# A six-layer transformer kernel on eight cores: idle matmuls in TensorE's gaps, one load queue, and another written-out order of the two tiles

## What was changed

The line numbers here are those of the two files.

1. **Idle matmuls.** VectorE sets `idle` to zero first of all. TensorE waits for it, then runs WARM = 14 matmuls of 512 columns on it, before its merged order begins. A new stream `f` (`idling`) yields single matmuls of 256 columns into a part of PSUM that is unused at that point; `UNUSED[i]` names the bank, and is set after some twenty steps of a tile (two of them shown below). TENSOR holds 104 letters `f`: 33 ahead of the first mixture step (eleven of them right behind x0T of tile 0), none from there until tile 1's mixture 0 is done, 70 between that and x6T of tile 1, and one ahead of the last step.
2. **Loads.** All on SyncE's queue, in the order head, first part of `watt`, rest of head, context, mask, then as before; the wait for the first load (L377) is gone, and ScalarE issues none.
3. **Order.** All four strings are new; the steps are the same and keep their order within each stream. On TensorE tile 0's first mixture step now stands behind at0 of tile 1's mha 0 (before: behind x2T of tile 1). Tile 1's first mixture step stands behind the 15th up of tile 0's (before: behind the 8th up and 5th down). Tile 0's whole mha 1 and the first step of its mha 2 stand within tile 1's mixture 0 (before: up to the half of mha 1's transposes). Behind tile 1's mixture 0, tile 1's mha 1 is mixed with the rest of tile 0's mha 2, tile 1's mha 2 with six ups and five downs of tile 0's mixture 1, and behind x6T of tile 1 there are two ups and three downs of tile 0 and all 16 steps of tile 1 (before: three ups or four and five to six downs of tile 0, and those 16).

```diff
@@ -42,6 +42,7 @@
+WARM = 14
@@ -100,19 +101,21 @@
-    "000c1d00cd10c0d0101ww010000101110www1010110w01w10wwwg10011000010100010001100h0100010010011000011110110000111110110110111"
-    "11111011000101010010110101100111001111101g0000001001h10110101110111010110101")
+    "0fffffffffff010dcff0fff0c1d0cf0100ffffd1ffff01fff0w00wf01ff011f1f0wwww00ww010ww011010g1000100000100011001000010000100010"
+    "0101000h1111101101101111011110010111011011111010fffff0f1fff10100f10fff111fffff10fff01ffffffffffffffffff1fff1fff10ffffff0"
+    "0g111100fffffffffffff1fff10000f00f0f101h101111011110111110f1")
 SCALAR = (
-    "0c0d10c0d01w0w010110010101w01g1g010001001whw01001w00w0h1110001110011011011w1100110100w011100111001w1101g00001h01g110h110"
-    "1101")
+    "0dc010c00d100w1w011000010w1g00g1001001w0100100w0100010h11h10101011110011011101001w11001w1w0101w1100g110w0110g010h11011h0"
+    "1111")
 VECTOR = (
-    "00w0c0dc1d100101ww00110010101wwg0g100101001101000h0101h0100101001011101011101111010010100111010011001011001g1010g1g0gg10"
-    "gg0h1hhgh1h1hghghgh01h001h010101101101011010101")
+    "00w0c01c1d00d101ww00100100w010g0g10010110000w01001001101h00h10110101011011110101110101011010010100100110ggg10g11g0g1g01g"
+    "10g1gg1000h1h0h1h0h1hh0h1h0hh110111011101110101")
 POOL = (
-    "cwwwwwdwwwwwwwwwwwwwwwd0www0w0ww0w10wcw01ww0w10w1w1w111ww00101w1ww01")
+    "cwwwwwdwwwwwwwwwwwwwwwwww0w00w0ww0w0ww0w0w1c11w111110dww0w0www1w1101")
 TABLE = ["natural_log_exp_and_others"]
+UNUSED = [None] * TILES
@@ -373,9 +376,11 @@
             sp.dma_start(head[:, 0:H_FIRST], t["head"][:, 0:H_FIRST]).then_inc(head_in, 16)
+            at = slice(W_PARTS[0], W_PARTS[1])
+            sp.dma_start(watt[:, at], t["watt"][:, at]).then_inc(watt_in[0], 16)
             sp.dma_start(head[:, H_FIRST:N_HEAD], t["head"][:, H_FIRST:N_HEAD]).then_inc(head2_in, 16)
-            sp.wait_ge(head_in, 16)
             sp.dma_start(cs[:].rearrange("p t d -> p (t d)"), t["ctx"]).then_inc(ctx_in, 16)
+            sp.dma_start(kmask8[:], t["mask"]).then_inc(mask_in, 16)
             for n in (1, 2):
@@ -403,6 +408,13 @@
+            def idling():
+
+                while True:
+                    i = 0 if UNUSED[0] else 1
+                    mm(at_bank(UNUSED[i], i, TWO, TWO), idle[:, 0:P], idle[:, 0:TWO], start=True, stop=True)
+                    yield
+
             def project(out, name, src):
@@ -421,6 +433,7 @@
                     transpose(at_bank("x", i), xs[:, i]).then_inc(*pe_did[i].done("x2T"))
+                    UNUSED[i] = "a"
                     yield
...
@@ -573,6 +598,7 @@
                     pe.wait_ge(*dve_w.after("b2x"))
+                UNUSED[i] = None
                 for kind, n in downs_of_mixture(f):
@@ -635,6 +661,8 @@
                         last.then_inc(*pe_did[i].done(f"1.down{n}"))
+                    if (kind, n) == ("down", (PAIRS0, E)[f] - 1):
+                        UNUSED[i] = "a"
                     yield
@@ -671,7 +699,10 @@
-            merge(pe, {"0": tile(0), "1": tile(1), "c": context(0), "d": context(1), "g": gating(0), "h": gating(1), "w": shared()}, TENSOR)
+            pe.wait_ge(idle_filled, 1)
+            for _ in range(WARM):
+                mm(at_bank("b", 0, 0, BANK), idle[:, 0:P], idle[:], start=True, stop=True)
+            merge(pe, {"0": tile(0), "1": tile(1), "c": context(0), "d": context(1), "g": gating(0), "h": gating(1), "w": shared(), "f": idling()}, TENSOR)
@@ -830,10 +861,7 @@
-            at = slice(W_PARTS[0], W_PARTS[1])
-            act.dma_start(watt[:, at], t["watt"][:, at]).then_inc(watt_in[0], 16)
             nc.scalar.preload_act_table_set("natural_log_exp_and_others")
-            act.dma_start(kmask8[:], t["mask"]).then_inc(mask_in, 16)
             merge(act, {"0": tile(0), "1": tile(1), "c": context(0), "d": context(1), "g": gating(0), "h": gating(1), "w": shared()}, SCALAR)
@@ -1134,6 +1162,8 @@
+            v.memset(idle[:], 0.0).then_inc(idle_filled, 1)
+
             dve.wait_ge(watt_in[0], 16)
```

More of the change, by code:

```diff
@@ L139, in merge @@
     for name in streams:
-        assert next(streams[name], "ended") == "ended", name
+        assert name == "f" or next(streams[name], "ended") == "ended", name
 def y_home(f, e):
@@ L298, in build @@
         wmix32_in = [sem(f"wmix32_in{n}") for n in loads]
-        filled, rotated, masked, rows_done = sem("filled"), sem("rotated"), sem("masked"), sem("rows_done")
+        filled, rotated, masked, idle_filled = sem("filled"), sem("rotated"), sem("masked"), sem("idle_filled")
         hi_by_pool = Signal(sem("wmix_hi_by_pool"), parts0)
@@ L435, in single @@
                 last.then_inc(*pe_did[i].done(f"v{a}"))
+                UNUSED[i] = "b" if a and i else None
                 yield
@@ L443, in single @@
                 last.then_inc(*pe_did[i].done(f"s{a}"))
+                UNUSED[i] = "c"
                 yield
@@ L454, in single @@
                 last.then_inc(*pe_did[i].done(f"o{a}"))
+                UNUSED[i] = "x"
                 yield
@@ L483, in mha @@
                     mm(at_bank("c", i), xT[:, i], weight("m2q"), start=True, stop=True).then_inc(*pe_did[i].done("m2.qt"))
+                UNUSED[i] = "b" if m else "c"
                 yield
```

## The program it belongs to

```
x = LN(x + attention(x))               one head, rotary tables, softmax
x = LN(x + cross_attention(x, ctx))    16 heads of 8, masked
x = LN(x + attention_and_experts(x))   one head, then 8 experts of width 512, dense, relu, softmax gates
x = LN(x + local_attention(x))         16 heads of 8
x = LN(x + cross_attention(x, ctx))    16 heads, two inner norms, gelu
x = LN(x + experts(x))                 8 experts of width 256, silu(x Wg) * (x Wu), top-2 gates computed densely
```

## Baseline

| | |
|---|---|
| time, median of 3 runs | 133.53 us (133.44 to 134.96) |
| the profiled execution's own time | 133.25 us |
| its span on the slowest core (core 2), first to last instruction | 131.5 us |
| spans of the eight cores | 127.4 to 131.5 us |
| outside the span | 1.75 us |
| TensorE busy, VectorE, ScalarE, GpSimd (core 2) | 84%, 65%, 43%, 40% |

### Profiler output for the unedited kernel

The page is one execution under the profiler, slowest core; times in us unless marked ns, Lnnn a source line. Parts: engine busy times, 40 slices in busy tenths (PEclk is TensorE's granted clock), DMA queues, the critical chain, the costliest instruction groups (busy, mean ns, idle before and its releaser), DMA issues.

```text
span 131.5 us, 3291 instructions; the slowest of 8 cores (127.4 to 131.5 us)
## 1 busy us (share of the span) xinstructions
PE 110.6 (84%) x1214; PEld 89.9 (68%) x1214; DVE 85.9 (65%) x285; ACT 56.7 (43%) x161; POOL 53.0 (40%) x89
## 2 busy tenths in 40 slices
PE   0297998979999999999999878986892699999950
PEld 0175874745777899999979744854471499999950
DVE  0256746774745856463869558838846599999992
ACT  3003121523325678975557455155490541623310
POOL 8100379999400698999555400001011158000011
PEclk9999999995999999999999997797555556999999
DMA  3379999999920000000000000000000000000001
GB/s 77 102 132 289 289 293 317 347 328 353 394 87 0 2 5 2 5 0 0 5 0 0 5 0 7 0 0 2 0 5 0 0 0 0 0 5 2 5 0 40
DMA packets 2480, 10.19 MB, mean 78 GB/s; under 512 B 408, under 2 KB 1056, under 8 KB 1568
## 3 DMA queue, kind: packets, MB, share of 16 engines
q1 hardware_dynamic: 2176, 9.68, 23.4%
q10 hardware_dynamic: 288, 0.30, 0.7%
HBM read 9.84 MB, written 0.13 MB: 76 GB/s over the span
## 4 chain that ended last, share of the span: by engine, by line
PE 75%; DVE 9%; DMA 8%; issue 2%; ACT 2%; POOL 1%; POOLq 0%; SPq 0%
PE bank L399 8%; PE bank L402 8%; PE bank L403 7%; PE bank L404 7%; PE bank L635 6%; PE bank L621 6%; PE bank L527 6%; PE bank L407 4%; DMA watt<-in_watt 4%; PE bank L511 4%; DMA head<-in_head 4%; PE bank L668 3%; PE bank L416 2%; PE bank L410 2%; DVE probs L941 2%
## 5 line engine op out<-in xcount | busy, mean ns | idle before, releaser
L402 PE MATMUL bank<-x,wmix 128*128 128x128 f16 x128 | 25.0, 228 | 0.0
L404 PE MATMUL bank<-x,wmix 128*128 128x128 f16 x128 | 25.0, 228 | 0.0
L403 PE MATMUL bank<-x,wmix 128*128 128x128 f16 x128 | 25.0, 228 | 0.0
L1165 POOL TENSOR_TENSOR wmix<-wmix 128x512 f16<-128x512 f32 (+1 forms) x24 | 23.9, 1000 | 0.9
L1183 POOL TENSOR_TENSOR rstd<-ve,half 128x1 f32<-128x1 f32 x8 | 4.7, 589 | 47.4 <-DVE ve L855 47.4
L1179 POOL TENSOR_TENSOR h<-h 128x256 f16<-128x256 f32 x16 | 10.6, 671 | 14.9 <-ACT h L779 14.8
L402 PEld LDWEIGHTS bank<-x,wmix 128*128 128x128 f16 x128 | 13.5, 106 | 0.4
L403 PEld LDWEIGHTS bank<-x,wmix 128*128 128x128 f16 x128 | 13.1, 103 | 0.3
L404 PEld LDWEIGHTS bank<-x,wmix 128*128 128x128 f16 x128 | 13.2, 103 | 0.0
L997 DVE SCALAR_TENSOR_TENSOR ys<-bank,gates,ys 128x128 f32<-128x128 f32 x30 | 9.8, 345 | 3.1 <-PE bank L621 2.7
L770 ACT ACTIVATE h<-bank 128x256 f32<-128x256 f32 x16 | 6.1, 383 | 11.6 <-PE bank L404 11.6
(11 more groups left out here) (189 smaller groups left out, 254.5 us busy)
## 6 DMA issues: line engine op xcount, KB each, us to landing
wmix<-in_wmix SPq DMA_DIRECT2D x7, 1024.0 KB, 17.5
watt<-in_watt SPq DMA_DIRECT2D x1, 900.0 KB, 20.9
watt<-in_watt SPq DMA_DIRECT2D x1, 584.0 KB, 6.8
watt<-in_watt ACTq DMA_DIRECT2D x1, 256.0 KB, 4.9
watt<-in_watt SPq DMA_DIRECT2D x1, 256.0 KB, 5.5
head<-in_head SPq DMA_DIRECT2D x1, 192.0 KB, 4.7
cs<-in_ctx SPq DMA_DIRECT2D x1, 128.0 KB, 3.2
out<-head SPq DMA_DIRECT2D x2, 64.0 KB, 1.5
```

The lines of the kernel that those rows point to most:

```text
L402: mm(out, left(0), right(0), start=first, stop=False, skip_group_check=check)
L403: mm(out, left(0), right(1), start=False, stop=False, skip_group_check=check)
L404: return mm(out, left(1), right(0), start=False, stop=last, skip_group_check=check)
L1165: g.tensor_tensor(wmix[:, 1, at], wmix32[:, at], wmix[:, 0, at], ALU.subtract).then_inc(*lo_by_pool.done(n))
```

## Expected

Bound: half-clock chains in A and C, TensorE in B. Stages A to E, 36.2 + 34.5 + 34.3 + 13.0 + 4.7 = 122.7, plus 0.6 slowest core, 1.75 outside the span and 0.28 to the median: 125.3 us, range 122 to 128.

## Timing with the edit

The edit saved 5.3% of the run time.

The changed kernel takes 126.22 us (median of 8 runs, 125.88 to 126.30); the kernel before took 133.44 beside it (132.69 to 135.32). The ratio is 0.947, with a 95% interval of 0.945 to 0.949: 7.2 us faster. The profiled execution took 126.46 us, and its slowest core, core 6, spans 124.6.

The account below looks back on a forecast made before the run.

Parts of the forecast that it names:

- Rivals 1 and 3: Clock still falls in Stage C, 128 to 131, chance 0.14; idle matmuls don't hold it, about 149, chance 0.06.
- Stage A: Start to the first mixture matmul: 36.2 us forecast, 42.24 before; ends 32.6 and 39.
- the warm-up's price: At the start: fourteen idle matmuls put the first transpose 1.1 us later, bounds 0 and 1.7.
- The deferred steps: Tile 1's at1, oT, w, x2T and a gate product moved behind the mixture's start: 1.5 us less before it.
- Load queue: Loads at the start, context issued about 3.8 us sooner: worth 0 to 0.4 us.
- Stage B: First mixture matmul to end of tile 1's mixture 0, TensorE-bound: 34.5 us forecast, 30.3 before; ends 33.9 and 37.
- Stage C: End of tile 1's mixture 0 to its mixture 1 input: 34.3 us forecast, 40.2 before; ends 31 and 39.
- the stalls: In Stage C, VectorE instructions held up beside GpSimd splits behind la and l4: 0.9 + 0.8 = 1.7 us.
- Stage D: Tile 1's mixture 1 input to last matmul: 13.0 us with VectorE the bound, 14.1 before; ends 11.6 and 14.1.
- rival 4: VectorE doesn't bind Stage D, and Stage A ends nearer TensorE's own work: 121.5 us, chance 0.07.
- Rival 2: Idle matmuls stand in the way: 131.6 us if half lie on the path, up to 136 if all; chance 0.09.
- Rival 5: Changed order no better: Stage B stalls to 37, Stage C takes 39, 132.5 us in all; chance 0.05.

Follow-up runs that it names:

- no_idle: The changed kernel without any idle matmul, new order and load queue kept; 133.76 us, ratio 0.998 to the kernel before.
- old_order: The four orders of before, with 95 idle matmuls laid in, 14 in front and the new load queue; 126.34 us, ratio 0.949.
- warm6: The changed kernel with 6 idle matmuls in front instead of 14; 124.28 us, ratio 0.939.
- old_queue: The changed kernel with the loads issued as before the change; 125.77 us, ratio 0.946.
- splits_warm6_oldq: splits_warm6 with the loads issued as before the change; 124.33 us over six runs, ratio 0.933.
- splits_early: The changed kernel with seven GpSimd splits and a block of keys moved into GpSimd's idle stretch, their ScalarE copies ahead; 123.87 us, ratio 0.936.
- twice_idle: The changed kernel with each of the 104 idle matmuls in the order written twice (208); 130.79 us.
- splits_warm6: The changed kernel with the early GpSimd splits and 6 idle matmuls in front instead of 14; 122.26 us, ratio 0.9225.
- no_warm: The changed kernel without the 14 idle matmuls in front, the 104 kept; median of three runs 125.35 us, a fourth 131.33, ratio 0.946.

## Review

### Why the prediction was right, step by step

The forecast, 125.3 us with its own range of 122 to 128, is 0.9 under the result. Its first ground, that the idle matmuls would hold the clock through every stage, is what happened, and `no_idle` and `old_order` show that it is the whole of the gain, to the 1 us or so that `no_idle` resolves: with the idle matmuls either order takes 126.2 to 126.3, without them either takes 133.8. Rivals 1 and 3 are out by the clock rows. Of the signs named, the full clock, the seven table loads and the mixture near 36 came; tile 1's input came at 107.71, not near 105, and VectorE was not the bound at the end. The other steps did worse than the sum shows, and that the sum came out so near is in part luck: A, B and C took 3.0 us more than forecast, of which the 1.1 too many in D and the 0.6 added for the slowest core cover 1.7.

- **Stage A**, 36.2 against 36.66. The step that failed is the warm-up's price. The sum had 1.1 us (bounds 0 and 1.7) from the end of the idle matmuls against the head of the kernel before, 5.48; on core 6 the transpose came at 7.13, 1.65 later, as the clock rose only at the end of the fourteen. And the same change brings the head by 3.71, so that the transpose could have started 3.4 us sooner; `warm6` gets 2.2 of them at the mixture. The 33 idle matmuls of the order up to there have no term in the sum; on core 1 they cost 1.2 us. The deferred steps, 1.5 in the sum, are 1.2 in `old_order`. GpSimd's first split came 2.0 us sooner (17.10 to 15.09), not 3.8.
- **Load queue**, 0 to 0.4. Near at this place (`old_queue` -0.4, `splits_warm6_oldq` +1.5) for a wrong reason: not GpSimd's slack made it worthless but the warm-up in front. "It is what lets the mixture start 6 us sooner" is refuted, since with the old queue it starts at 35.58.
- **Stage B**, 34.5 against 35.24. TensorE is busy for 35.21, so the 0.3 for waits was not needed, and the work moved in was mis-sized: 3.9 in the sum, 5.0 in the trace. Half of the gap is tile 0's second set of four score transposes in mha 1 (T1), 0.53 us, which stood just behind B in the kernel before and is in no term of the sum; B has eight of these transposes now and had four.
- **Stage C**, 34.3 against 36.10. A term that was mis-sized is the stalls, 1.7: `splits_early` gives 2.2 back in this stage. I had counted two instructions, l4 of tile 0 (90.28) and la of tile 1 (100.00); lb of tile 0 (87.65) is a third on the path, since it holds up the product that the next scores need. The remaining 1.3 us of the miss are not settled. The sum has no term for idle matmuls in the way, which `twice_idle` makes likely, but no run took it apart.
- **Stage D**, 13.0 against 11.9. The step "VectorE becomes the bound" is wrong: TensorE is busy for 11.88 of 11.90 us, VectorE for 11.32. Matmul content alone, 11.5, was the better forecast, and rival 4 had it right in this half.
- **Rival 2**, idle matmuls in the way: partly true. They are on the path in front (2 us), and in the order they cost at least the 1.2 us of stage A and, as argued, less than the 4.6 us that doubled ones cost.
- **Rival 5**, the order is no better: true in its conclusion, as 126.34 against 126.22 shows, though not in its place. Neither B nor C stalled; what A, C and D win, B pays.

### What to carry to other kernels

Where cores lose clock at different moments, the program pays for the unluckiest one; look at the spread over the cores before the mean clock, and count idle matmuls as freight that buys the spread away. A cost hidden by another (a late load behind a warm-up) reads as zero in a test that undoes one part, so after an edit that removes the cover the test has to be made again. Where two profiles are compared by stages, the cuts have to stand at the same event in both. Here GpSimd's splits cost nothing beside VectorE instructions that read banks, and an order written by hand has to be moved on all engines together.

### What was not expected of the hardware

- With all loads on SyncE's queue the first transpose starts at 3.75 to 4.20 us on the eight cores of `splits_warm6`, and in `no_warm`, where nothing stands ahead of it, the head lands at 3.14 to 3.95; with the old queue, in which ScalarE issues the first part of `watt` beside it, four cores start at 4.07 to 4.31 and four at 5.22 to 5.40. The slowest core pays. Which of the three edits to the queue does it was not run.
- Under fourteen idle matmuls of 512 columns the cores' clocks rise at different times: core 0 had ended them after 4.70 us of work, core 6 after 6.15. Their transposes follow at 5.72 and 7.13, and the projections between 7.02 and 8.48. With six in front (2.74 us of work) all eight cores start the transpose at 3.71 to 3.77 and the projection between 5.46 and 6.28.
- VectorE's score passes of 512 columns from a bank run at 0.69 us beside a GpSimd split, while a 128-column instruction with two inputs in SBUF takes 1.2 us there in place of 0.35.
